# z's second part pair by pair, and two VectorE instructions in halves, in a graph layer's edge loop

## What was changed

The second part of z was subtracted in two instructions (three pairs and one pair) and is now subtracted in four, one pair each; the weighing of the values and the split of hid are each cut into two instructions of half the columns. The counts that others wait for follow: zlo_done counts ST = 5 per chunk in place of 3, hidlo_done and pv_done two in place of one, and the first half of the sums waits for the first half of the weighed values alone.

```diff
                         if c.old(1):
-                            act.wait_ge(hidlo_done, c.value())
+                            act.wait_ge(hidlo_done, 2 * c.value())
...
                                 dve.wait_ge(zhi_done, 2 * c.value())
-                                dve.wait_ge(zlo_done, 3 * c.value())
+                                dve.wait_ge(zlo_done, ST * c.value())
...
-                        pv = rv[:, s, :, 0:O].rearrange("p t (d h) -> p t d h", h=H)
-                        v.tensor_tensor(pv, pv, rv[:, s, :, O + D:].unsqueeze(2).broadcast_to([P, TC, DH, H]),
-                                        ALU.mult).then_inc(pv_done, 1)
+                        for k in (0, TC // 2):
+                            ts = slice(k, k + TC // 2)
+                            pv = rv[:, s, ts, 0:O].rearrange("p t (d h) -> p t d h", h=H)
+                            v.tensor_tensor(pv, pv, rv[:, s, ts, O + D:].unsqueeze(2).broadcast_to([P, TC // 2, DH, H]),
+                                            ALU.mult).then_inc(pv_done, 1)
...
-                        v.tensor_tensor(hidlo[:, :], hid[:, :], hidhi[:, :].bitcast(fp32), ALU.subtract).then_inc(hidlo_done, 1)
+                        for e in (slice(0, CH // 2), slice(CH // 2, CH)):
+                            v.tensor_tensor(hidlo[:, e], hid[:, e], hidhi[:, e].bitcast(fp32), ALU.subtract).then_inc(hidlo_done, 1)
...
-                        rest(slice(0, 3))
+                        for j in range(3):
+                            rest(slice(j, j + 1))
                         dve.wait_ge(zhi_done, 2 * n)
-                        rest(slice(3, ST - 1))
+                        for j in range(3, ST - 1):
+                            rest(slice(j, j + 1))
...
-                        pe.wait_ge(zlo_done, 3 * n)
+                        pe.wait_ge(zlo_done, ST * n)
...
-                        pe.wait_ge(hidlo_done, c.value() + 1)
+                        pe.wait_ge(hidlo_done, 2 * c.value() + 2)
...
                         if half == 0:
-                            pe.wait_ge(pv_done, n)
+                            pe.wait_ge(pv_done, 2 * n - 1)
...
                         else:
+                            pe.wait_ge(pv_done, 2 * n)
                             pe.wait_ge(ota_done, n)
```

## The program it belongs to

```python
def tensor_product(x_e, sh, w, C):
    acc = sh[:, 0:1] * (x_e @ C[:, 0, :])
    for s in range(1, S):
        acc = acc + sh[:, s:s + 1] * (x_e @ C[:, s, :])
    return acc * w

def mlp2(x, w1, b1, w2, b2):
    return jax.nn.relu(x @ w1 + b1) @ w2 + b2
...
q = (tfn_features @ Wq).reshape(n, H, DQK)
x_dst = tfn_features[edge_dst]
wk = mlp2(edge_features, k_w1, k_b1, k_w2, k_b2)
wv = mlp2(edge_features, v_w1, v_b1, v_w2, v_b2)
k = tensor_product(x_dst, edge_sh, wk, Cqk).reshape(-1, H, DQK)
v = tensor_product(x_dst, edge_sh, wv, Cv).reshape(-1, H, DV)
attn = jnp.einsum('ehd,ehd->eh', q[edge_src], k)
amax = jax.ops.segment_max(attn, edge_src, num_segments=n)
ex = jnp.exp(attn - amax[edge_src])
denom = jax.ops.segment_sum(ex, edge_src, num_segments=n)
alpha = ex / (denom[edge_src] + 1e-16)
upd = jax.ops.segment_sum(v * alpha[..., None], edge_src, num_segments=n)
```

## Where the time went without the edit

| what | value |
|---|---|
| time, median of 3 runs | 4926.42 us (4915.56 to 4927.47) |
| time of the profiled execution | 4921.03 us |
| its span | 4919.0 us |
| mean granted TensorE clock | 0.963 |
| TensorE busy | 4577.5 us, 93% |
| VectorE busy | 4041.2 us, 82% |
| GpSimd busy | 3590.7 us, 73% |
| ScalarE busy | 3556.0 us, 72% |
| DMA | 1010.60 MB, mean 205 GB/s |

### Profiler output for the unedited kernel

The page is one execution under the profiler, slowest core; times in us unless marked ns, Lnnn a source line. Parts: engine busy times, 40 slices in busy tenths (PEclk is TensorE's granted clock), DMA queues, the critical chain, the costliest instruction groups (busy, mean ns, idle before and its releaser), DMA issues. The chain is left out here.

```text
span 4919.0 us, 113636 instructions
## 1 busy us (share of the span) xinstructions
PE 4577.5 (93%) x33989; PEld 4299.6 (87%) x33989; DVE 4041.2 (82%) x5039; ACT 3556.0 (72%) x6878; POOL 3590.7 (73%) x3396
## 2 busy tenths in 40 slices
PE   7999999999999999999999999999999999998256
PEld 6999999999999999999998999999999999998144
DVE  4888988888898888889888888888988888886335
ACT  3677777777777777777777777777777777777136
POOL 3777777777777777777777777777777777775370
PEclk9999999999999999999999999999999999998578
DMA  8999999999999999999999999999999999996220
GB/s 209 203 220 216 225 217 216 217 220 224 217 223 216 214 215 226 217 215 227 218 226 216 220 218 221 216 221 213 225 218 216 225 219 218 217 220 159 91 76 27
DMA packets 522147, 1010.60 MB, mean 205 GB/s; under 512 B 120832, under 2 KB 379072, under 8 KB 471800
## 3 DMA queue, kind: packets, MB, share of 16 engines
q1 hardware_dynamic: 403544, 758.08, 66.5%
q0 software_dynamic: 112960, 242.16, 21.7%
q10 hardware_dynamic: 5600, 9.83, 0.7%
HBM read 830.78 MB, written 186.16 MB: 207 GB/s over the span
## 5 line engine op out<-in xcount | busy, mean ns | idle before, releaser
L856 PE MATMUL psum<-chi,zhi 128*128 128x256 f32 x7840 | 2202.8, 288 | 0.0
L553 POOL DMA_INDIRECT gq<-qtab,idxs x1568 | 1794.8, 1145 | 477.8 <-issue 474.2
L859 PE MATMUL psum<-clo,zhi 128*128 128x256 f32 x7840 | 2124.8, 280 | 0.0
L548 POOL DMA_INDIRECT gx<-in_xg,idxs x1568 | 1542.1, 984 | 543.6 <-issue 477.3
L858 PE MATMUL psum<-chi,zlo 128*128 128x256 f32 x6272 | 1756.2, 280 | 0.0
L856 PEld LDWEIGHTS psum<-chi,zhi 128*128 128x128 f32 x7840 | 1478.5, 189 | 2.2 <-issue 2.2
L712 DVE TENSOR_TENSOR z<-psum,shb 128x1536 f32<-128x1536 f32 (+1 forms) x784 | 1132.2, 1485 | 418.6 <-PE psum L828 413.8
L859 PEld LDWEIGHTS psum<-clo,zhi 128*128 128x128 f32 x7840 | 1475.5, 188 | 0.0
L858 PEld LDWEIGHTS psum<-chi,zlo 128*128 128x128 f32 x6272 | 1183.1, 189 | 2.0 <-issue 2.0
L601 ACT ACTIVATE zhi<-z 128x1536 fp32r<-128x1536 f32 (+1 forms) x784 | 991.5, 1265 | 2.8 <-DVE z L712 2.2
L739 DVE TENSOR_TENSOR zlo<-z,zhi 128x1536 fp32r<-128x1536 f32 (+1 forms) x784 | 929.2, 1225 | 0.0
(11 more groups left out here) (212 smaller groups left out, 5671.8 us busy)
## 6 DMA issues: line engine op xcount, KB each, us to landing
shb<-shc SPq DMA_DIRECT2D x392, 640.0 KB
shb<-shc SPq DMA_DIRECT2D x392, 512.0 KB
rows<-ot SPq DMA_DIRECT2D x392, 416.0 KB
e<-in_eT SPq DMA_DIRECT2D x392, 128.0 KB
drow<-rankd SPq DMA_DIRECT2D x392, 128.0 KB
gx<-in_xg,idxs POOLq DMA_INDIRECT x1568
gq<-qtab,idxs POOLq DMA_INDIRECT x1568
qtab<-qs ACTq DMA_DIRECT2D x25, 256.0 KB, 5.6
```

The source lines that it names most:

```text
L548: nc.gpsimd.indirect_dma_start(out=gx[:, s, k, :], out_offset=None, in_=xg[:, :], in_offset=bass.IndirectOffsetOnAxis(ap=ids[:, k:k + 1], ...
L553: nc.gpsimd.indirect_dma_start(out=gq[:, s, k, :], out_offset=None, in_=qtab[:, :], in_offset=bass.IndirectOffsetOnAxis(ap=ids[:, TC + k:T ...
L856: mm(tpb[:, k, :], zhi[:, s, j, e], chi[:, j, :], start=(j == 0), stop=False)
L859: last = mm(tpb[:, k, :], zhi[:, s, j, e], clo[:, j, :], start=False, stop=(j == ST - 1))
```

## A guess before measuring

GpSimd (997 of 1000 us) and TensorE (978) were taken to be at their limit. Of at most 98 us of TensorE's waits, 75 were taken off the 4926.42 us before, for 4850 us, 8 times in 10 between 4812 and 4918.

## Measured

Change in run time: -3.2%.

The changed kernel takes 4768.71 us (median of 3 runs, 4764.08 to 4769.49) against 4926.42 us before: a ratio of 0.9684, 95% interval 0.9661 to 0.9707. The forecast of 4850 us had the direction, and the gain is twice what it said: 158 us in place of 76.

A forecast was written before the change was run, and what follows sets the result against it.

The forecast's parts named there:

- GpSimd and TensorE are both at their limit: Steady stretch of the loop: TensorE busy 978 of 1000 us, GpSimd's gathers with their issue gaps filling 997 us.
- A gather held to the end of the running VectorE instruction: GpSimd's gathers: one started during VectorE's long subtraction took 2.25 us, not 0.94; holds cost 94 us of each 1000.
- The earlier signals are worth nothing: Signals the halves could give earlier gain nothing by themselves, since TensorE waits for gathered rows, not zlo, hidlo or weighed values.
- About half of the holds would go: GpSimd's gathers: shorter VectorE pieces remove about half of the hold time, some 0.5 us of a chunk's 11.3 us.
- VectorE pays 0.33 us per chunk from its idle time: Five more VectorE instructions at about 0.065 us each, taken from 1.03 us per chunk idle for the turned rows.
- The DMA engines could cap the gain: Case against the full gain: the DMA engines, 0.96 busy, could limit it; no size or chance of its own given.
- The gain capped by TensorE's recorded waits for rows: TensorE's waits in the loop, 0.25 us per chunk, mostly vanish: at most 2.2% of 4430 us, 98 us; 75 taken.

## Looking back

### Why the gain came, and why it was twice the forecast

**The main cause.** Before the change GpSimd, which starts nine gathers in some chunks and eight in the rest, was the slowest engine of the loop: busy time and issue gaps filled 4001 of 4000 us. It was that slow because gathers were held, 0.97 us per chunk, while VectorE ran instructions with both inputs in SBUF, above all the three-pair subtraction of z's second part (1.77 us long). TensorE, which needs 10.96 us per chunk, got a chunk each 11.32 us. Pair by pair the holds are 0.26 us per chunk, GpSimd gets ahead and from 300 to 4300 us TensorE never waits for rows. With the subtraction's split alone the kernel took 4760.17 us, with the two halves alone 4912.05 us, with the subtraction in one instruction 5118.45 us, and with one gather less per chunk and VectorE untouched 4757.15 us. That fixes it from both sides: the same gain comes from shorter holds and from less work for GpSimd.

How GpSimd came to be late is seen in the lead of a chunk: the time from the start of its last gather of node rows to the start of its turn on TensorE, worked out from the starts in the trace. For 24 chunks in a row, from the hundredth on:

```
before  7.2 7.2 7.2 7.5 10.4 12.2 12.4 12.5 11.0 11.0 10.9 11.2 9.7 9.7 9.7 10.0 8.5 8.5 8.4 8.7 7.2 7.2 7.3 7.6
after   22.1 22.6 23.2 22.6 22.1 22.6 23.2 22.6 22.1 22.6 23.2 22.6 22.1 22.6 23.2 22.6 22.1 22.6 23.2 22.6 22.1 22.6 23.2 22.6
```

Before, the lead falls by about 1.3 us in four chunks until the rows come too late; TensorE stands, the lead is some 5 us longer, and it falls again. After, it is at the most that four buffers allow, and stays. Why TensorE's wait comes in pieces of 2.9 us in the mean and not as 0.3 us in each chunk was not looked into.

**Point by point.**

- That GpSimd and TensorE are both at their limit: held for GpSimd alone. Its busy share of 73% hid it, since the 0.30 us of issue after each gather are not busy time. TensorE, busy 978 of 1000 us, was not: part of that was matmuls at half clock, and in the kernel before 196 of 347 spacings of four chunks in the middle of the loop were already 43.82 us, while their mean was 45.28.
- A gather held to the end of the running VectorE instruction with all operands in SBUF, and let in between two pieces: held. It ends 0.82 us after that instruction; 2 of 259 held gathers were let in only after the last piece.
- The earlier signals are worth nothing: held. The two halves alone brought 15 us and left the loop's pace at 11.32 us per chunk.
- About half of the holds would go, 0.5 us per chunk: it was 0.70 (0.97 to 0.26). This did not matter, as 0.36 was enough for TensorE to become the limit.
- VectorE pays 0.33 us per chunk from its idle time: held. Its busy time rose by 0.31 us per chunk, from 9.85 to 10.16, and 0.80 us per chunk stayed idle; none of it reached TensorE.
- The DMA engines could cap the gain: they did not. They went from 219 to 226 GB/s at a busy share of 0.98.
- The gain capped by TensorE's recorded waits for rows, 88.3 us in 4000 or 98 us over the loop, with 75 taken: here the forecast failed. From 300 to 4300 us all of these waits went, and the gain went beyond them. What counted was the distance between GpSimd's pace and TensorE's own. Over the 350 chunks in the middle of the loop the kernel takes 3961.4 us before (11.32 per chunk) and 3834.2 after (10.96): 127.2 us, or 0.36 us per chunk in place of the 0.25 that the waits gave. The whole loop is shorter by 152 us. The recorded waits are only two thirds of the distance. In these chunks of the kernel before TensorE stood still for 84.9 us; the other 42 us fit the 88.7 us that it spent at half clock, in which it does half the work (44 us). With the subtraction in one instruction the same sum comes out: 308 us over TensorE's own pace, 215 standing, 93 left, and half of 191 us at half clock is 96.
- The half clock is thus where a third of TensorE's lost time is found, but the runs do not show it as a second cause. With the two halves alone it was 68.3 us at half clock in place of 88.7, and the 350 chunks took 3962.9 us all the same, with TensorE standing 90.6 us in place of 84.9: GpSimd set the pace. No run has the waits without the drops.
- The range ended at 4812 us, only 16 us below what all of the 98 us would give (4828); no term stood for the time at half clock.

The granted clock of 1300 to 2300 us in the kernel before was 0.99, and a hundredth of the loop's 4430 us is 44 us (an estimate from that rounded figure); the forecast gave it no term. The Trainium skill, TensorE: Matmul & The Clock Gate, section HAM oscillation — how this bites in real kernels, describes the pattern: TensorE waits for a DMA, the gate falls to half, and the next piece of work starts at half speed. The trace agrees: after the wait of 2.63 us the four turns took 1.11 us instead of 0.60.

### What to carry to other kernels

Count GpSimd's issue gaps with its busy time before calling it idle: 73% busy was 100% occupied. Where it starts indirect gathers, look at which VectorE instructions have both inputs in SBUF, and cut the long ones: the hold nearly always ends with the instruction, a cut costs VectorE about 0.07 us, and it pays only as long as GpSimd is the engine that is late. When a change takes the pace from a slow engine to TensorE, price it by the distance between the two paces and not by TensorE's recorded waits: here the trace before showed 45.28 us for four chunks in the mean and 43.82 in the undisturbed ones, and 0.36 us in each of 392 chunks is an estimate of 143 us, where the waits alone gave 98.

### What the runs showed of the hardware that was not expected

- The hold's end is sharp: a held gather ended 0.81 to 0.82 us after the end of the VectorE instruction that held it (10th to 90th percentile), in three kernels and for z's subtraction of 0.69 to 2.3 us, and in 257 of 259 cases it got in between back-to-back pieces that left no idle time on VectorE.
- Gathers beside instructions that read PSUM took 0.94 to 0.96 us whatever the VectorE instruction's length (the products of z take 1.76 and 1.21 us).
- A larger hold can go with a shorter time: with seven gathers per chunk in place of eight the mean gather of node rows took 1228 ns and the kernel 4757.15 us.
